# Causal linear attention with a gated FFN, 16 batches on one core: q and k projected two pairs ahead, a new order of TensorE's slots, half-height value sums, and another head and tail

**Profile.** The page is one execution under the profiler, slowest core; times in us unless marked ns, Lnnn a source line. Parts: engine busy times, 40 slices in busy tenths (PEclk is TensorE's granted clock), DMA queues, the critical chain, the costliest instruction groups (busy, mean ns, idle before and its releaser), DMA issues.

```text
span 1082.6 us, 38185 instructions
## 1 busy us (share of the span) xinstructions
PE 1003.6 (93%) x15050; PEld 587.4 (54%) x15050; DVE 810.4 (75%) x1816; ACT 739.4 (68%) x1345; POOL 645.8 (60%) x664
## 2 busy tenths in 40 slices
PE   5689999999999999999999999999999999999995
PEld 2345555555555555555555555555556555555553
DVE  6877777877777777787777778777777777777763
ACT  4566766776777766767766767667777677677662
POOL 4555656665665665665655656655656556566564
PEclk8989999999999999999999999999999999999998
DMA  4122343524334242332424234262433434243332
GB/s 133 29 60 60 63 92 57 106 53 97 65 63 95 58 96 59 71 88 62 96 58 99 58 69 93 57 100 58 79 81 63 92 58 97 60 73 78 60 81 56
DMA packets 289906, 80.45 MB, mean 74 GB/s; under 512 B 263104, under 2 KB 289344, under 8 KB 289728
## 3 DMA queue, kind: packets, MB, share of 16 engines
q1 hardware_dynamic: 289728, 78.00, 35.9%
HBM read 11.08 MB, written 4.19 MB: 14 GB/s over the span
## 4 chain that ended last, share of the span: by engine, by line
PE 72%; DVE 10%; issue 9%; DMA 3%; POOL 3%; SPq 2%; ACT 1%; POOLq 0%; ACTq 0%; DVEq 0%
PE b_s L647 8%; PE b_s L620 7%; PE b_t L603 6%; PE b_n L587 5%; PE b_s L640 5%; PE b_n L593 3%; PE b_n L543 3%; PE b_n L544 3%; PE b_n L545 3%; PE b_s L629 3%; PE b_y L543 2%; PE b_y L544 2%; PE b_y L545 2%; PE b_x L543 2%; DVE weights L1065 2%
## 5 line engine op out<-in xcount | busy, mean ns | idle before, releaser
L426 POOL TENSOR_TENSOR w_lo<-weights,w_hi 128x512 f16<-128x512 f32 x256 | 296.7, 1159 | 398.5 <-ACT w_hi L870 398.4
L1065 DVE SCALAR_TENSOR_TENSOR weights<-b_s,causal 128x512 f32<-128x512 f32 x256 | 176.7, 690 | 74.4 <-PE b_s L620 72.4
L870 ACT ACTIVATE w_hi<-weights 128x512 f16<-128x512 f32 x256 | 161.2, 630 | 64.0 <-DVE weights L1065 63.5
L839 ACT ACTIVATE q_sq<-b_q 128x512 f32<-128x512 f32 x128 | 76.4, 597 | 157.3 <-PE b_q L545 157.3
L1094 DVE SCALAR_TENSOR_TENSOR q_lo<-b_q,norm_inv,q_hi 128x512 f16<-128x512 f32 x128 | 96.1, 751 | 85.5 <-ACT q_hi L851 85.5
L432 POOL TENSOR_TENSOR o_lo<-o,o_hi 128x512 f16<-128x512 f32 x128 | 148.3, 1159 | 1.8 <-ACT o_hi L883 1.8
L851 ACT ACTIVATE q_hi<-b_q,norm_inv 128x512 f16<-128x512 f32 x128 | 87.9, 687 | 48.5 <-POOL norm_inv L419 48.3
L647 PE MATMUL b_s<-v_hi,w_hi 128*128 128x66 f16 x1024 | 120.0, 194 | 0.1
L647 PE MATMUL b_s<-v_lo,w_hi 128*128 128x66 f16 x1024 | 119.2, 193 | 0.0
L647 PE MATMUL b_s<-v_hi,w_lo 128*128 128x66 f16 x1024 | 118.4, 193 | 0.0
L647 PEld LDWEIGHTS b_s<-v_hi,w_hi 128*128 128x128 f16 x1024 | 93.7, 97 | 31.4 <-issue 12.8
(11 more groups left out here) (218 smaller groups left out, 2870.5 us busy)
## 6 DMA issues: line engine op xcount, KB each, us to landing
x_in<-X SPq DMA_DIRECT2D x16, 256.0 KB, 4.2
x_res<-X SPq DMA_DIRECT2D x16, 256.0 KB, 4.3
out<-out_sb SPq DMA_DIRECT2D x16, 256.0 KB, 3.0
k_tok<-k_hi SPq DMA_TRANSPOSE x128, 2.3
k_tok<-k_lo SPq DMA_TRANSPOSE x128, 2.4
oT_hi<-o_hi SPq DMA_TRANSPOSE x128, 2.5
oT_lo<-o_lo SPq DMA_TRANSPOSE x128, 2.4
wv<-WvT SPq DMA_DIRECT2D x1, 512.0 KB, 4.1
```

Of the source, the lines that this page charges most:

```text
L426: pool.tensor_tensor(w_lo[:, h], weights[:, h], w_hi[:, h], ALU.subtract).then_inc(w_lo_ready[h], 1)
L870: act.activation(w_hi[:, h], weights[:, h], ACT.Copy).then_inc(w_hi_ready[h], 1)
L1065: dve.scalar_tensor_tensor(out=weights[:, h], in0=b_s_both[:, h].rearrange("p (c q) -> p c q", c=C), scalar=W_SCALE, in1=causal_all, op0=A ...
```

**Old kernel.**

| what | value |
| --- | --- |
| time, median of 3 runs | 1089.67 us (1088.88 to 1090.86) |
| profiled execution, own time | 1084.34 us |
| its span | 1082.6 us |
| TensorE matmuls busy | 1003.6 us, 93% |
| VectorE busy | 810.4 us, 75% |
| ScalarE busy | 739.4 us, 68% |
| GpSimd busy | 645.8 us, 60% |
| mean granted TensorE clock | 0.986 of full speed |

**Task.**

```python
def attention(X, Wq, Wk, Wv, Wo, bo):            # 16 heads of 64
    q, k, v = heads(X @ Wq.T), heads(X @ Wk.T), heads(X @ Wv.T)
    qn = max over tokens of norm(q); kn = max over tokens of norm(k)   # per head
    q, k = q / qn, k / kn
    kv  = cumsum(k[..., :, None] * v[..., None, :], axis=tokens)
    num = cumsum(v) + einsum('bhnd,bhnde->bhne', q, kv)
    den = arange(1, n + 1) + einsum('bhnd,bhnd->bhn', q, cumsum(k))
    return (num / den) joined over heads @ Wo.T + bo

def ffn(x, w_gate, w_up, w_down):                # int weights times 1/127
    return (silu(x @ wg.T) * (x @ wu.T)) @ wd.T

x  = X                                           # (16, 512, 128) float32
xn = layernorm(x)
out = x + attention(xn, ...) * silu(ffn(xn, ...))   # FFN hidden size 384
```

**Change tried.** The loop over pairs now projects q and k of the pair after the next. q has three buffers and k and the transposed keys two, and pairs 0 and 1 are both projected ahead of the loop. On TensorE the state products move from behind the norm-spreading matmul to just behind the norms; the value sums move from before the FFN slice to behind it, so that the norm-spreading matmul stands directly ahead of the wait and of the FFN slice. The table of value sums holds the rows of both heads apart, high rows and low rows in each half of the partitions, so that one head's value sum is a matmul over 64 partitions instead of 128. ScalarE and VectorE copy and split the states earlier, GpSimd makes the outputs' low half before the weights', and SyncE turns both output halves ahead of the keys. In the head, the second half of the q and k weights and the FFN weights are prepared before the loop, and the statistics of batch 1 move behind the first pair's other work. The last pair's outputs are transposed by TensorE instead of a DMA.

```diff
-        q_hi = sb("q_hi", [P, 2, N], F16)
-        q_lo = sb("q_lo", [P, 2, N], F16)
-        k_hi = sb("k_hi", [P, N], F16)
-        k_lo = sb("k_lo", [P, N], F16)
-        k_tok = sb("k_tok", [P, 2, 3, P], F16)
+        q_hi = sb("q_hi", [P, 3, N], F16)
+        q_lo = sb("q_lo", [P, 3, N], F16)
+        k_hi = sb("k_hi", [P, 2, N], F16)
+        k_lo = sb("k_lo", [P, 2, N], F16)
+        k_tok = sb("k_tok", [P, 2, 2, 3, P], F16)
...
+        def q_bank(n):
+            return b_s_both[:, 0] if n == 1 else b_q[:, :]
+
+        def k_bank(n):
+            return b_s_both[:, 1] if n == 1 else b_k[:, :]
+
+        first_banks = (b_x[:, :], b_y[:, :], b_x[:, :], b_y[:, :])
...
             def turn_keys(n):
-                if some(n):
-                    sp.wait_ge(state_ps, n)
+                if some(n - 1):
+                    sp.wait_ge(state_ps, n - 1)
                 sp.wait_ge(k_hi_ready, n + 1)
-                sp.dma_start(k_tok[:, 0], k_hi[:, 0:3 * P], transpose=True).then_inc(k_tok_in, 16)
+                sp.dma_start(k_tok[:, n % 2, 0], k_hi[:, n % 2, 0:3 * P], transpose=True).then_inc(k_tok_in[n % 2], 16)
                 sp.wait_ge(k_lo_ready, n + 1)
-                sp.dma_start(k_tok[:, 1], k_lo[:, 0:3 * P], transpose=True).then_inc(k_tok_in, 16)
+                sp.dma_start(k_tok[:, n % 2, 1], k_lo[:, n % 2, 0:3 * P], transpose=True).then_inc(k_tok_in[n % 2], 16)
...
                     if not (first and t == 0):
                         turn_outputs_hi(u - 1)
+                        turn_outputs_lo(u - 1)
                     if t == 3:
                         if not first:
                             store(b - 1)
@@ -381,14 +394,10 @@
                         if b + 2 < NB:
                             sp.wait_ge(xn_ready, b + 2)
                             load_x(b + 2)
-                    if not (last and t == NP - 1):
-                        turn_keys(u + 1)
-                    if not (first and t == 0):
-                        turn_outputs_lo(u - 1)
+                    if u + 2 < PAIRS:
+                        turn_keys(u + 2)
...
                     if t in (3, 5, 7):
                         hidden_lo(b, (t - 3) // 2)
-                    split_weights(u, 0)
-                    if not (last and t == NP - 1):
-                        invert_norms(u + 1)
-                    split_weights(u, 1)
                     if not (first and t == 0):
                         outputs_lo(u - 1)
+                    split_weights(u, 0)
+                    if u + 2 < PAIRS:
+                        invert_norms(u + 2)
+                    split_weights(u, 1)
...
             def project_qk(n):
                 t = n % NP
-                if some(n):
-                    pe.wait_ge(q_lo_ready, n)
-                split_product(b_q[:, :], tile(wq_p, t), x_of(n // NP)).then_inc(q_ps, 1)
-                if some(n):
-                    pe.wait_ge(k_lo_ready, n)
-                split_product(b_k[:, :], tile(wk_p, t), x_of(n // NP)).then_inc(k_ps, 1)
+                if some(n - 1):
+                    pe.wait_ge(q_lo_ready, n if n > 2 else 1)
+                split_product(q_bank(n), tile(wq_p, t), x_of(n // NP)).then_inc(q_ps, 1)
+                if n == 1:
+                    norms(0)
+                if some(n - 1):
+                    pe.wait_ge(k_lo_ready, n if n > 2 else 1)
+                split_product(k_bank(n), tile(wk_p, t), x_of(n // NP)).then_inc(k_ps, 1)
...
-                pe.wait_ge(q_lo_ready, u + 1)
-                pe.wait_ge(k_lo_ready, u + 1)
+                pe.wait_ge(q_lo_ready, u + 1 if some(u) else 2)
+                pe.wait_ge(k_lo_ready, u + 1 if some(u) else 2)
                 if some(u):
                     pe.wait_ge(o_ready, u)
                 for c in range(C):
@@ -617,7 +635,7 @@
                     for p, (k_part, q_part) in enumerate(((k_hi, q_hi), (k_hi, q_lo), (k_lo, q_hi))):
                         for h in range(2):
                             rows = slice(h * DH, (h + 1) * DH)
-                            mm = pe.matmul(b_s_both[:, h, cols], k_part[rows, cols], q_part[rows, u % 2, cols],
+                            mm = pe.matmul(b_s_both[:, h, cols], k_part[rows, u % 2, cols], q_part[rows, u % 3, cols],
                                            start=(p == 0), stop=(p == 2), skip_group_check=True)
                             if c == C - 1 and p == 2:
                                 mm.then_inc(scores_ps, 1)
@@ -626,7 +644,8 @@
                 pe.wait_ge(weights_ready, 2 * u + 2)
                 for c in range(1, C):
                     for h in range(2):
-                        pe.matmul(o_bank(h)[:, c], chunk_pick[:, c - 1], vs[:, (u // NP) % 2, 2 * (u % NP) + h],
+                        rows = slice(h * DH, (h + 1) * DH)
+                        pe.matmul(o_bank(h)[:, c], chunk_pick[rows, c - 1], vs[rows, (u // NP) % 2, 2 * (u % NP) + h],
                                   start=(c == 1), stop=False, skip_group_check=True)
...
-                pe.wait_ge(oT_hi_in[u % 2], 16 * (u // 2 + 1))
-                pe.wait_ge(oT_lo_in[u % 2], 16 * (u // 2 + 1))
+                if u == PAIRS - 1:
+                    pe.wait_ge(oT_hi_last, 1)
+                    pe.wait_ge(oT_lo_last, 1)
+                else:
+                    pe.wait_ge(oT_hi_in[u % 2], 16 * (u // 2 + 1))
+                    pe.wait_ge(oT_lo_in[u % 2], 16 * (u // 2 + 1))
                 if t == 0 and some(mixed_before):
                     pe.wait_ge(mixed_ready, mixed_before)
...
-                split_product(b_t[0:2 * 32, :], (xc_hi[:, :], xc_lo[:, :]), [w[:, halves[half]] for w in wv_p])\
+                split_product(b_t[:, :], (xc_hi[:, :], xc_lo[:, :]), [w[:, halves[half]] for w in wv_p])\
                     .then_inc(vs_ps, 1)
...
             project_qk(0)
+            pe.wait_ge(wv_scaled, 2)
+            project_qk(1)
             sum_xn(0)
-            norms(0)
             spread_norms(0)
             v_weights(1)
+            values(0, 0, 0, first_banks[0])
+            norms(1)
             pe.wait_ge(scale_step, 1)
-            pe.wait_ge(wv_scaled, 2)
-            for c in range(C):
+            values(0, 0, 1, first_banks[1])
+            spread_norms(1)
+            for c in range(2, C):
+                pe.wait_ge(v_lo_ready, c - 1)
                 values(0, 0, c, first_banks[c])
...
                     u = b * NP + t
-                    n = u + 1
+                    n = u + 2
                     half, pair = t // 4, t % 4
-                    more = not (last and t == NP - 1)
+                    more = n < PAIRS
 
                     if more:
-                        if first and t == 3:
+                        if first and t == 2:
                             qk_weights(2)
                         project_qk(n)
                     if first and t == 0:
@@ -769,6 +797,15 @@
                         pe.wait_ge(gate_ready, b)
                     if more:
                         norms(n)
+                    if t == 3 and not first:
+                        pe.wait_ge(out_ready, b)
+                    if t == 4 and not last:
+                        pe.wait_ge(xc_lo_ready, b + 2)
+                    if t in (0, 1) and first:
+                        pe.wait_ge(vs_lo_ready, t + 1)
+                    if t in (6, 7) and not last:
+                        pe.wait_ge(vs_lo_ready, 2 * b + t - 3)
+                    states(u, half, pair, NP * b + (4 if t < 4 else 8))
 
                     if t < 5 or not last:
                         pe.wait_ge(v_lo_ready, NP * b + 4 + t)
@@ -783,17 +820,6 @@
 
                     if more:
                         spread_norms(n)
-                    if t == 3 and not first:
-                        pe.wait_ge(out_ready, b)
-                    if t == 4 and not last:
-                        pe.wait_ge(xc_lo_ready, b + 2)
-                    if t in (0, 1) and first:
-                        pe.wait_ge(vs_lo_ready, t + 1)
-                    if t in (6, 7) and not last:
-                        pe.wait_ge(vs_lo_ready, 2 * b + t - 3)
-                    states(u, half, pair, NP * b + (4 if t < 4 else 8))
-                    sums_before(u)
-
                     if more:
                         pe.wait_ge(norm_sq_ready, n + 1)
                     if first and t == 0:
@@ -805,6 +831,7 @@
                     if t == 7:
                         ffn_down(b)
 
+                    sums_before(u)
                     attend_before(u)
...
             batches(body)
-            project_out(NB * NP - 2)
-            project_out(NB * NP - 1)
+            project_out(PAIRS - 2)
+            pe.wait_ge(o_ready, PAIRS)
+            for c in range(C):
+                mm = pe.transpose(b_q[:, c * P:(c + 1) * P], o[:, (PAIRS - 1) % 2, c].rearrange("p h e -> p (h e)"),
+                                  ident[:, :])
+            mm.then_inc(oT_ps_last, 1)
+            project_out(PAIRS - 1)
```

(124 more changed lines are left out.)

42 lines of the change are left out of this document (18 added, 24 removed).

**Outcome.** The edit saved 2.5% of the run time.

The kernel became faster: 1060.5 us (median of 4 runs, 1057.13 to 1064.13) against 1089.28 before; the ratio is 0.9746, with a 95% interval of 0.9717 to 0.9776. The forecast was 1070 us, with a range of 1040 to 1092. The profiled execution of the changed kernel has a span of 1059.1 us, 23.5 less than before.

The account below looks back on a forecast made before the run. The prediction took TensorE to bound the kernel where the change acts. Its terms, 20 + 13 + 19 + 8 - 45 = 15 us off 1089.67, were leaned a little further to 1070 us, range 1040 to 1092.

Parts of the forecast that it names:

- The waits for the state's low half and before the state products go, 20 us: TensorE's waits for the state's low half (11.0 us) and most before the state products (9.8) should end: about 20 us.
- Half-height sums save 0.10 us a pair, 13 us: Six value-sum matmuls on TensorE: two heads side by side should halve 0.20 us, saving 0.10 in 128 pairs, 13 us.
- The new order of the slots saves one to two changes of tiling a pair, 19 us: TensorE's order: one to two fewer tiling changes per pair, about 0.1 us each, saving 13 to 25 us, say 19.
- Head and tail give 8 us: Layer-norm and weight work moved out of the first pairs, and a tail without its last transposing DMA: 8 us saved.
- The norm-spreading matmul now stands directly ahead of the FFN product that overwrites its bank, 45 us lost: TensorE before the FFN product: a new wait of about 0.4 us in seven of eight pairs, 45 us added.

**Why the forecast was right in the total and wrong in one of its steps.**

The cause, as the runs show it: the kernel gained because waits of TensorE for other engines went away. Projecting q and k two pairs ahead took the waits for the turned keys away, and only with it could the state products (keys times values) move ahead of the values without waits for keys. There their time covers the wait for the norm columns, which VectorE makes for the norm-spreading matmul, and the state's halves are ready before they are needed.

Two things have to be known for the runs. In the changed kernel GpSimd makes the outputs' low half ahead of the weights'; in 11 batches this subtraction then ran beside a short VectorE instruction of the layer-norm statistics and held it for 1.17 us instead of 0.16. GpSimd's old order, the outputs' low half last, takes this collision out. Undoing parts of the change gives this stair, each ratio against the kernel before on its own chip (1087 us, and 1089.28 for the whole change):

| kernel | time, us | ratio (95%) |
| --- | --- | --- |
| the change with one pair of lead and the state products at their old place (no collision) | 1075.35 | 0.989 (0.9873 to 0.9906) |
| also two pairs of lead (no collision) | 1064.57 | 0.9769 (0.9727 to 0.9812) |
| also the state products ahead of the values, but GpSimd's old order (no collision) | 1052.45 | 0.9672 (0.9644 to 0.9701) |
| the whole change (collision in 11 batches) | 1060.5 | 0.9746 (0.9717 to 0.9776) |

About 12 us came from everything else in the change, 11 from the lead, 12 from the early state products, and 8 were lost to GpSimd's new order. Of the first 12 us the profiled executions show 8.4, of which 5.8 lie ahead of the ninth pair; no run put the head, the tail, SyncE's order or the place of the value sums back alone. The third step also carries GpSimd's old order, which costs the changed kernel about 3 us at the end, so the early state products may be worth a little more than it shows. The lead and the order are no sum of independent parts: with the new order and only one pair of lead the kernel took 1111.03 us, slower than before, with 47.3 us of waits for keys.

The traces of the second and the third kernel show what the early state products did. Time of TensorE from the first matmul of one slot to the first of the next, over the 112 pairs from the ninth on, in us:

| stretch of TensorE's list, and the wait in it | state products at the old place | ahead of the values |
| --- | --- | --- |
| values, to the norm-spreading matmul (for the norm columns) | 93.4 | 73.7 |
| FFN slice and value sums, to the states' part (for the state's halves) | 134.2 | 106.8 |
| norm-spreading matmul, to the next slot (for VectorE to read its result) | 35.3 | 62.1 |
| projections of q and k, to the scores (for the outputs of the pair before) | 155.7 | 169.9 |
| state products, to the next slot (a change of tiling behind them) | 72.1 | 72.2 |
| all others | 396.5 | 391.3 |
| sum | 887.2 | 876.0 |

Two waits became 47 us shorter, two others 41 us longer, and the stretch with the change of tiling stayed as it was.

Point by point:

- *The waits for the state's low half and before the state products go, 20 us.* Right: 11.0 and 9.8 us before, 0.5 and nothing after. The wait for the state's halves was larger than the list told: the weight loads stood for the high half in 80 pairs before.
- *Half-height sums save 0.10 us a pair, 13 us.* The mechanism was right, the size a little high. The six matmuls held TensorE for 0.20 us before and 0.10 after; with GpSimd's old order in both kernels, full-height sums took 1060.82 us and half-height ones 1052.45, so 8.4 us. In the traces of these two, FFN slice and sums differ by 10.7 us over the 112 pairs, close to 0.10 us each; the wait of the scores takes 6.0 of it back, and some other slots gain 3. With the state products at their old place nothing of it was left: there the FFN slices, the value sums and the waits behind them together held TensorE 134.2 us over 112 pairs with half-height sums, and 134.7 us with the full-height sums of the kernel before, since the states' part behind them waited for the state's halves.
- *The new order of the slots saves one to two changes of tiling a pair, 19 us.* This is the step that failed. The row behind it, 0.14 us from the last state product to the next matmul where neighbours stand 0.03 apart, was read rightly, but that distance did not go away: it is 0.13 us after the change (605.28 to 605.41), now ahead of the values. The Trainium skill, "TensorEngine Tiling (Array Packing)", section "Key Properties", says that a change of tiling mode drains the engine; these rows agree with a cost of about 0.1 us each, but by the program's order a pair has six changes now where it had seven. The one that went stood between the norm-spreading matmul and the state products, 0.32 us from start to start (610.42 to 610.74 before). From the norm-spreading matmul to the next slot it is now 0.55 us in the mean, because TensorE waits there, so nothing of the saving can be read. What shrank is the distance from the last value matmul to the norm-spreading one, 0.37 us to 0.22, and that was a wait for VectorE's norm columns. The forecast had left it out: in the list of idle time it hides behind the drawn end of the value matmul. With the state products put back it returned: 19.7 us in the table above, and 126 pairs in the weight loads' waits. With the 27.4 us at the state's halves this stands in place of the forecast's tilings. So by a wrong mechanism the term came near the right size, which is luck: free of the collision, the early state products gave 12 us, net of 41 us of longer waits.
- *Head and tail give 8 us.* Right in the sum: the ninth pair began 4.0 us earlier, and from the last pair's first score matmul to the end it took 15.8 us instead of 19.5. But the forecast put the tail down to the transposing DMA that it no longer has. With GpSimd's old order it has none either, and takes 19.0 us: that order alone takes 3.2 of the 3.7 us away.
- *The norm-spreading matmul now stands directly ahead of the FFN product that overwrites its bank, 45 us lost.* Right in kind, too high: 33.2 us at the FFN and 3.8 at the value sums of the pairs that have no FFN work, 37.0 in all in the list of waits. By the table above the stretch grew by 26.8 us over 112 pairs, 0.24 us each.
- *Not foreseen: a loss in GpSimd's list.* The forecast costed no move on GpSimd. Its subtraction for the outputs' low half, moved to the front, held the VectorE instruction in 11 of 14 batches; TensorE then stood for the norm columns, and such a pair took 9.42 us against 8.32 to 8.43 in the other three. GpSimd's order put back alone gave 8 us.
- *Not foreseen: a wait of the scores for the pair before.* In the last pair of a batch TensorE now comes early to scores that need the normalised outputs, while VectorE is still splitting the value sums of the next batch:

```profile
601.69 0.74 DVE L1095 SCALAR_TENSOR_TENSOR vs<-b_t,lo_rows,vs 128x512 f16<-128x512 f32 x1
602.35 0.20 DVE L1121 RECIPROCAL rden<-b_s 128x8 f32<-128x8 f32 x1
602.58 0.69 DVE L1123 TENSOR_TENSOR o<-b_s,rden 128x512 f32<-128x512 f32 x1
```

```profile
603.42 0.23 PE L638 MATMUL b_s<-q_hi,k_hi 64*128 64x128 f16 x2 [0.74 <-DVE o L1123]
```

  This wait of about 0.7 us stands in the last pair of each of the first 15 batches; before, the list had it in none of them (its 8.8 us were 7.7 in the third pair and 1.1 in the very last). No kernel was run that moves this split, so what it costs in the total stays open.

So the total was met in part by luck: one term came near for the wrong reason, and two losses were missing. The forecast's sum was 15 us, the measured gain 28.8; at least 8 us of the difference is the smaller loss at the new wait (37 instead of 45 us); the rest is not split further.

**What to carry to other kernels.**

Where one engine is the pace, read the waits of its weight loads and the distance from a releaser's end to the next start beside the list of idle time: a wait shorter than the drawn tail of the matmul before it shows there alone. Cost a second stage of lead together with the order that it permits, since here it was worth 11 us at the old order and 50 to 59 at the new. Compare variants with the same disturbance: an experiment that only shifts a list can move it into or out of a collision between engines, here worth 8 us where the effects under test were worth 8 to 12.

**What the runs showed of the hardware.**

A VectorE instruction of 128 x 4 elements with both inputs in SBUF took 1.17 us instead of 0.16 when GpSimd's 1.16 us subtraction, which reads SBUF, had begun 0.01 us earlier, in 11 batches. In the three where GpSimd's began at the same moment or 0.1 us later, VectorE's took 0.16 us though the two overlapped. Moving the GpSimd instruction brought all 16 back to 0.16 us. The Trainium skill, "SBUF — State Buffer", section "Who interferes with whom", says that a VectorE instruction with two SBUF inputs contends with a GpSimd instruction that reads SBUF; the trace agrees, and shows the short instruction held until the long one ends (587.36 + 1.16 = 588.52 and 587.38 + 1.17 = 588.55 us).

A change of tiling cost TensorE about 0.1 us. From the last value sum to the first matmul of the states' part it is 0.13 us where the sums are of full height and the tiling changes, and 0.03 us where both are of half height. Ahead of the sums it is the other way round: the FFN slice takes 0.10 us more up to half-height sums than up to full-height ones.
